# Keys stacked right after the convolution, the last normalization taken one sample at a time, and the second sample's queries placed by transfers

**Trace summary.** How to read it: one execution, slowest core, us unless ns; L and a number is a source line. 1 busy time by engine, 2 the same in 40 slices (tenths; PEclk the granted TensorE clock), 3 DMA queues, 4 the chain that set the end, 5 groups by cost and what they waited for, 6 DMA issues and landing times.

```text
span 157.5 us, 3836 instructions; the slowest of 8 cores (154.1 to 157.5 us)
## 1 busy us (share of the span) xinstructions
PE 134.8 (86%) x1054; PEld 99.2 (63%) x1054; DVE 108.9 (69%) x234; ACT 96.7 (61%) x190; POOL 73.2 (46%) x120
## 2 busy tenths in 40 slices
PE   5999999787999999999771746997999997899771
PEld 4776775586988999999551334753344332778661
DVE  3826455638454699999996624799677986965962
ACT  5774972379565999653003240368978999856850
POOL 3055169779564799995069200234222410101740
PEclk9999999999999999999997585599999999999998
DMA  3999978920543655601413110000000000000001
GB/s 120 223 303 315 319 264 297 341 79 4 173 126 100 192 178 149 189 3 44 111 23 69 69 54 2 0 4 0 0 6 2 0 4 2 4 0 0 0 2 67
DMA packets 6377, 15.12 MB, mean 96 GB/s; under 512 B 742, under 2 KB 2037, under 8 KB 6005
## 3 DMA queue, kind: packets, MB, share of 16 engines
q1 hardware_dynamic: 6357, 14.88, 31.1%
HBM read 14.21 MB, written 0.67 MB: 94 GB/s over the span
## 4 chain that ended last, share of the span: by engine, by line
PE 58%; DMA 10%; SPq 8%; ACT 8%; issue 7%; DVE 6%; DVEq 1%; ACTq 0%
PE bank L1186 12%; DMA kz<-att_k_dram 7%; PE bank L1293 6%; PE bank L1224 6%; PE bank L1318 4%; PE bank L1097 4%; PE bank L1340 4%; PE bank L1278 3%; SPq L428 3%; PE bank L1076 2%; DMA att_k_dram<-kpart 2%; PE bank L1095 2%; PE bank L1077 2%; ACT work L714 2%; SPq L328 2%
## 5 line engine op out<-in xcount | busy, mean ns | idle before, releaser
L486 POOL TENSOR_TENSOR w_low<-w_raw,w_high 128x512 fp32r<-128x512 f32 x18 | 23.6, 1314 | 11.6 <-ACT w_high L585 11.6
L989 DVE TENSOR_REDUCE mx<-bank 128x2 f32<-128x512 f32 x32 | 21.1, 687 | 10.0 <-PE bank L1293 9.7
L1186 PE MATMUL bank<-x_high,w_high 128*128 128x256 f32 x72 | 23.1, 321 | 1.0 <-DVE y L864 1.0
L1186 PE MATMUL bank<-x_high,w_low 128*128 128x256 f32 x72 | 20.4, 284 | 0.0
L1186 PE MATMUL bank<-x_low,w_high 128*128 128x256 f32 x72 | 20.3, 283 | 0.0
L1224 PE MATMUL bank<-w_raw,y 128*128 128x256 f32 x72 | 18.5, 381 | 0.8 <-DVE y L864 0.5
L714 ACT ACTIVATE work<-bank 128x512 f32<-128x512 f32 x32 | 17.3, 601 | 2.1 <-PE bank L1318 1.5
L1076 PE MATMUL bank<-warm 128*128 128x256 bf16 x63 | 16.2, 297 | 1.6 <-DVE warm L765 1.6
L1293 PE MATMUL bank<-kz,qs 128*128 128x512 bf16 x32 | 13.4, 436 | 3.5 <-DMA kz<-att_k_dram 3.5
L1077 PE MATMUL bank<-warm 128*128 128x256 bf16 x63 | 16.2, 296 | 0.0
L1186 PEld LDWEIGHTS bank<-x_high,w_high 128*128 128x128 f32 x72 | 13.7, 191 | 1.9 <-issue 1.5
(11 more groups left out here) (193 smaller groups left out, 317.9 us busy)
## 6 DMA issues: line engine op xcount, KB each, us to landing
w_raw<-in_experts SPq DMA_DIRECT2D x18, 384.0 KB, 3.4
front<-in_toeplitz SPq DMA_DIRECT2D x8, 256.0 KB, 6.4
front<-in_w_fc SPq DMA_DIRECT2D x1, 1024.0 KB, 4.8
front<-in_w_proj SPq DMA_DIRECT2D x1, 1024.0 KB, 8.4
pick_q<-in_pick_q SPq DMA_DIRECT2D x1, 576.0 KB, 10.3
att_k_dram<-kpart SPq DMA_DIRECT2D x3, 128.0 KB, 2.7
kz<-att_k_dram SPq DMA_DIRECT2D x2, 192.0 KB
ctx_t<-in_ctx_t SPq DMA_DIRECT2D x1, 256.0 KB, 3.3
```

The costliest lines, as they stand in the source:

```text
L486: nc.gpsimd.tensor_tensor(w_low[:, s, :], w_raw[:, j % WR, 0:WU], w_high[:, s, :].bitcast(F32), ALU.subtract).then_inc(w_low_ok, 1)
L989: nc.vector.tensor_reduce(mx[:, u, i % KB, :, i // KB], bank[:, g % 3, :].rearrange("p (e s) -> p e s", e=2), AX_X, ALU.max).then_inc(redu ...
L1186: mm = nc.tensor.matmul(o, w[:, j % WS, c], xs[:, k, :], start=(k == 0 and n == 0), stop=(k == KB - 1 and n == 2))
```

**Starting point.**

| what | us |
|---|---|
| time, median of 3 (range) | 158.95 (158.22 to 159.63) |
| the profiled execution: its time, and its span on the slowest core | 159.29, 157.5 |
| spans of the 8 cores | 154.1 to 157.5 |
| busy: TensorE, VectorE, ScalarE, GpSimd | 134.8, 108.9, 96.7, 73.2 |
| row maxima, 32 reductions on VectorE | 21.1, 687 ns each |
| exponentials, 32 on ScalarE | 17.3, 601 ns each |
| ternary scaling, 4 operations on GpSimd | 7.5, 1906 ns each |
| weights of one expert, from issue to landing (median of 18) | 3.4 |
| the keys' spill, from issue to landing (median of 3) | 2.7 |
| one issue of the keys' stack on the queue engine, by the chain | 0.49 to 0.82 |

**Task.**

```python
x = x + conv_attention(ctx, ctx, layernorm(x), ssm_kernel, D, 8)   # a causal convolution over L = 256 of k*v, 16 heads of 8 channels
x = x + experts(layernorm(x), ...)       # 16 routed experts (top 2 by sigmoid), 2 shared; every expert: w2(gelu(x g + gb) * (x w1 + b1)) + b2
x = x + attention(layernorm(x), ctx, mask, mask, Wq, bq, Wk, bk, Wv, bv)
x = x + w2 @ rms_norm(relu(w1 @ x) ** 2)   # w1, w2: ternary weights, scaled by the mean of |w| over groups of 64

def attention(target, source, target_mask, source_mask, Wq, bq, Wk, bk, Wv, bv):
    q = (Wq @ target + bq).reshape(b, 16, 8, t)
    k = (Wk @ source + bk).reshape(b, 16, 8, s)
    v = (Wv @ source + bv).reshape(b, 16, 8, s)
    dot = einsum('bhdt,bhds->bhts', q, k) / sqrt(8)
    mask = target_mask[:, :, :, None] * source_mask[:, :, None, :]
    dot = mask * dot - (1 - mask) * 1e6
    amap = softmax(dot, axis=-1) * mask
    return einsum('bhts,bhds->bhdt', amap, v).reshape(b, 128, t)
```

**Modification.**

- **Keys.** VectorE makes the masked keys in one operation before the first block's sum is added, and the parts follow at once (they were made between experts, the last at expert 13). The queue engine waits for the parts right behind the transfers of the last block's weights, spills and stacks them, and asks for experts 7 to 17 between and after this and the mask rows. The stack is 12 transfers of 64 KB, one a slot, in place of 6.
- **Samples.** After the last expert the first sample is added and its statistics are taken before the second is added. VectorE makes all parts of the queries, one sample after the other (ScalarE made two of three). The square root's table is loaded while the last expert runs, and the exponential's right after the roots.
- **Queries.** Only the first sample is placed by TensorE and ScalarE. The second goes to DRAM in 3 transfers and back in 12, which its first maxima wait for.
- **Order.** GpSimd's ternary scaling stands between the negations of the maxima instead of ahead of them; the other ternary steps stand one or two experts earlier; fewer filler matmuls stand ahead of the query projection.

```diff
...
 PLACED_FIRST = 5
-STACKS = B * PAIRS
+STACKS = PAIRS
 PLACE_BANK = tuple(3 + i for i in range(PLACED_FIRST)) + tuple(3 + i % 4 for i in range(STACKS - PLACED_FIRST))
-PLACES = {AHEAD - STACKS + i: divmod(i, PAIRS) for i in range(PLACED_FIRST, STACKS)}
-NEGATED_FIRST = 4
+PLACES = {2 * i - 7: i for i in range(PLACED_FIRST, STACKS)}
...
@@ -318,17 +318,16 @@
         for n in range(3):
             q.dma_start(dram[n].rearrange("c a l -> a c l"), parts[:, n, :]).then_inc(spilled, DMA)
 
-    def stack(q, dram, stacked):
-
-        for e in range(2):
-            for at, n in RUNS:
-                step = SLOTS_K[at + 1] - SLOTS_K[at] if n > 1 else 0
-                start = dram[SLOTS_K[at], 0, PAIRS * e]
-                src = bass.AP(start.tensor, start.offset, [[step * HD * H * BL, n], [H * BL, HD], [1, PAIRS * BL]])
-                q.dma_start(kz[SR * e + HD * at:SR * e + HD * (at + n), e], src).then_inc(stacked, DMA)
+    def stack(q, dram, e, stacked):
+
+        for slot in range(NSLOT):
+            start = dram[SLOTS_K[slot], 0, PAIRS * e]
+            src = bass.AP(start.tensor, start.offset, [[H * BL, HD], [1, PAIRS * BL]])
+            at = SR * e + HD * slot
+            q.dma_start(kz[at:at + HD, e], src).then_inc(stacked, DMA)
 
...
@@ -416,18 +415,28 @@
             for j in range(WS, WR):
                 weights_load(j)
             sp.wait_ge(convolved, CONV_PAIRS)
-            sp.dma_start(t_raw[:, 0, :].rearrange("p (n d) -> p n d", d=L), a["w_fc"]).then_inc(t_in, DMA)
-            sp.dma_start(t_raw[:, 1, :].rearrange("p (n h) -> p n h", h=HID), a["w_proj"]).then_inc(t_in, DMA)
+            sp.dma_start(t_raw[:, 0, :].rearrange("p (n d) -> p n d", d=L), a["w_fc"]).then_inc(t_in[0], DMA)
+            sp.dma_start(t_raw[:, 1, :].rearrange("p (n h) -> p n h", h=HID), a["w_proj"]).then_inc(t_in[1], DMA)
             sp.dma_start(pick_q[:, :, :, :].bitcast(U16), a["pick_q"]).then_inc(pick_in, DMA)
 
-            for j in range(WR, NE):
+            sp.wait_ge(k_parts, 1)
+            spill(sp, kpart, att_k_dram, k_spilled)
+            sp.wait_ge(k_spilled, SPILLED)
+            sp.wait_ge(kz_clear, 2)
+            stack(sp, att_k_dram, 0, k_stacked)
+            weights_load(WR)
+            stack(sp, att_k_dram, 1, k_stacked)
+            for j in range(WR + 1, WR + 3):
                 weights_load(j)
+
             sp.wait_ge(aug_step, AUG_STEPS)
             for t, slots in enumerate((SLOTS_Q, SLOTS_K)):
                 for s in range(NSLOT):
                     sp.dma_start(aug_dram[:, t, 1 + s], aug[:, t, 1 + slots[s], :]).then_inc(aug_out, DMA)
             sp.dma_start(aug_dram[:, 1, 0], aug[:, 1, 0, :]).then_inc(aug_out, DMA)
-            sp.wait_ge(kz_clear, 2)
+            for j in range(WR + 3, WR + 5):
+                weights_load(j)
+
             sp.wait_ge(aug_out, (2 * NSLOT + 1) * DMA)
             sp.wait_ge(cleared, 1)
             for b in range(B):
@@ -436,16 +445,22 @@
                         mask = aug_dram[b, t, 1]
                         src = bass.AP(mask.tensor, mask.offset, [[L, NSLOT], [0, PAIRS], [1, L]])
                         sp.dma_start(rows[MASK_AT[e]:MASK_AT[e] + NSLOT, :, L * b:L * b + L], src).then_inc(aug_in, DMA)
+                weights_load(WR + 5 + b)
             for e in range(2):
                 ones = aug_dram[0, 1, 0]
                 at = MAX_AT + PARTS * e
                 sp.dma_start(kz[at:at + PARTS, e, :, :], bass.AP(ones.tensor, ones.offset, [[0, PARTS], [0, B * PAIRS], [1, L]])).then_inc(aug_in, DMA)
-
-            sp.wait_ge(k_parts, 1)
-            spill(sp, kpart, att_k_dram, k_spilled)
-            sp.wait_ge(k_spilled, SPILLED)
-            stack(sp, att_k_dram, k_stacked)
-
+            for j in range(WR + 7, NE):
+                weights_load(j)
+
+            sp.wait_ge(q_parts, 2)
+            for part in range(3):
+                sp.dma_start(att_q_dram[part].rearrange("c a l -> a c l"), qpart[:, part, L:BL]).then_inc(q_spilled, DMA)
+            sp.wait_ge(q_spilled, SPILLED)
+            for e in range(2):
+                for slot in range(NSLOT):
+                    at = SR * e + HD * slot
+                    sp.dma_start(qs[at:at + HD, :, L:BL], att_q_dram[SLOTS_Q[slot], :, PAIRS * e:PAIRS * e + PAIRS]).then_inc(q2_in, DMA)
             for b in range(B):
                 sp.wait_ge(outed, b + 1)
...
@@ -493,6 +508,10 @@
             for j in range(1, WS):
                 weights_low(j)
 
+            pool.wait_ge(d_added, 1)
+            pool.wait_ge(k_high, 1)
+            nc.gpsimd.tensor_tensor(rest[:, 1, :], qkf[:, :], kpart[:, 0, :], ALU.subtract).then_inc(k_rest, 1)
+
...
 
-            pool.wait_ge(mask_in, DMA)
-            pool.wait_ge(k_biased, 1)
-            nc.gpsimd.tensor_tensor(qkf[:, :], qkf[:, :], mask_all[:, :], ALU.mult).then_inc(kf_ok, 1)
-
+            pool.wait_ge(k_mid, 1)
+            pool.wait_ge(k_rest, 1)
+            nc.gpsimd.tensor_tensor(kpart[:, 2, :], rest[:, 1, :], kpart[:, 1, :], ALU.subtract).then_inc(k_parts, 1)
             for b in range(B):
...
-                if j == 11:
-
-                    pool.wait_ge(k_high, 1)
-                    nc.gpsimd.tensor_tensor(rest[:, 1, :], qkf[:, :], kpart[:, 0, :], ALU.subtract).then_inc(k_rest, 1)
-                if j == 13:
-                    pool.wait_ge(k_mid, 1)
-                    pool.wait_ge(k_rest, 1)
-                    nc.gpsimd.tensor_tensor(kpart[:, 2, :], rest[:, 1, :], kpart[:, 1, :], ALU.subtract).then_inc(k_parts, 1)
             for n, j in enumerate(HELPED):
                 if j + 5 >= NE:
                     add_scaled(n)
 
-            pool.wait_ge(t_step, T_STEPS - 4)
-            for m in range(2):
-                for half in range(2):
-                    by_group, scale = t_piece(m, half, 2)[2], t_piece(m, half, 2)[4]
-                    nc.gpsimd.tensor_tensor(by_group, by_group, over_groups(scale), ALU.mult).then_inc(t_scaled, 1)
+            def scale_ternary(m, half):
+
+                by_group, scale = t_piece(m, half, 2)[2], t_piece(m, half, 2)[4]
+                nc.gpsimd.tensor_tensor(by_group, by_group, over_groups(scale), ALU.mult).then_inc(t_scaled, 1)
...
@@ -563,6 +572,10 @@
                 nc.gpsimd.tensor_copy(parts[1], mrest[:, u]).then_inc(negated, 1)
                 pool.wait_ge(negated, 5 * u + 4)
                 nc.gpsimd.tensor_tensor(parts[2], mrest[:, u], parts[1], ALU.subtract).then_inc(negated, 1)
+                if u == 0:
+                    pool.wait_ge(t_step, T_STEPS - 4)
+                if u < 4:
+                    scale_ternary(*divmod(u, 2))
 
...
             clear(qs[MAX_AT:P].rearrange("p a l -> p (a l)").bitcast(F32), cleared)
-            act.wait_ge(kv_done, 1)
-            nc.scalar.activation(qkf[:, :], bank[:, KEY_BANK, :], ACT.Identity, bias=bqk[:, 1:2]).then_inc(k_biased, 1)
+            act.wait_ge(kf_ok, 1)
+            nc.scalar.copy(kpart[:, 0, :], qkf[:, :]).then_inc(k_high, 1)
...
 
+            act.wait_ge(k_rest, 1)
+            nc.scalar.copy(kpart[:, 1, :], rest[:, 1, :]).then_inc(k_mid, 1)
             act.wait_ge(logged, 1)
...
-                    act.wait_ge(t_in, 2 * DMA)
                     m, n = divmod(j - 2, T_PIECES)
+                    act.wait_ge(t_in[m], DMA)
                     cols = slice(NW // T_PIECES * n, NW // T_PIECES * (n + 1))
                     nc.scalar.copy(t_w[:, m, cols], t_raw[:, m, cols]).then_inc(t_rounded, 1)
-                if j == 6:
-
-                    act.wait_ge(kf_ok, 1)
-                    nc.scalar.copy(kpart[:, 0, :], qkf[:, :]).then_inc(k_high, 1)
-                if j == 8:
-                    act.wait_ge(k_rest, 1)
-                    nc.scalar.copy(kpart[:, 1, :], rest[:, 1, :]).then_inc(k_mid, 1)
+                if j + 3 == NE:
+                    act.wait_ge(table_ok, 2)
+                    nc.scalar.activation(table[:, :], epsc[:, :], ACT.Sqrt).then_inc(table_ok, 1)
...
             for b in range(B):
                 norm_root(act, 2, b)
-            for b in range(B):
-                act.wait_ge(qf_ok, b + 1)
-                nc.scalar.copy(qpart[:, 0, L * b:L * b + L], qkf[:, L * b:L * b + L]).then_inc(q_high, 1)
-            for b in range(B):
-                act.wait_ge(q_rest, b + 1)
-                nc.scalar.copy(qpart[:, 1, L * b:L * b + L], rest[:, 0, L * b:L * b + L]).then_inc(q_mid, 1)
-
-            def stack_pair(b, n):
-
-                act.wait_ge(q_placed, PAIRS * b + n + 1)
-                nc.scalar.copy(qs[0:2 * SR, n, L * b:L * b + L], bank[0:2 * SR, PLACE_BANK[PAIRS * b + n], 0:L]).then_inc(q_stacked, 1)
+            act.wait_ge(table_ok, 3)
+            nc.scalar.activation(table[:, :], epsc[:, :], ACT.Exp).then_inc(table_ok, 1)
+
+            def stack_pair(n):
+
+                act.wait_ge(q_placed, n + 1)
+                nc.scalar.copy(qs[0:2 * SR, n, 0:L], bank[0:2 * SR, PLACE_BANK[n], 0:L]).then_inc(q_stacked, 1)
 
...
```

(148 more changed lines are left out.)

33 lines of the change are left out of this document (16 added, 17 removed).

**Forecast.** After the experts, the slower of keys and query chain was taken to bound: 158.95 - 8.3 gain + 2 (second sample's queries) + 2 (late expert weights) = 154.6, said as 154.0 us for the clock, range 150 to 158.

**Outcome.** The kernel now needs 6.0% more time.

The changed kernel takes 169.19 us (median of 4, 168.46 to 170.82); the kernel before takes 159.29 us beside it. The ratio is 1.060, with a 95% interval of 1.049 to 1.071: slower by 6%. In some executions, whatever the kernel, the cores of a die show a lower granted clock and the time is some per cent longer (161.16 us among the four of the second experiment is one); ratios leave them out. The profiled execution took 168.46 us, with a span of 166.7 us on its slowest core and 164.4 to 166.7 us on the eight.

The account below looks back on a forecast made before the run.

Parts of the forecast that it names:

- the way to the first exponential: From the last expert to the first exponential: shorter waits and query chain, table load and placing, gross gain 8.3 us.
- the wait for keys: Before the first maxima: TensorE idle 3.46 us because keys are spilled late; goes with keys in place early.
- two table loads: Between last expert and first exponential: square root's and exponential's table loads, 1.28 us each, leave the path.
- a slow normalization: In the query chain: normalization beside GpSimd's scaling takes 1.54 us where the first block's takes 0.4 us.
- one sample's statistics: In the query chain: the first sample no longer waits for the second's statistics, about 0.8 us.
- half of the placing: Before the first exponential: half of the placing of queries goes, which adds about 0.5 us.
- the clock: Slow-clock stretch to 102 us: part may vanish with the idle time, taking the sum from 154.6 to 154.0 us.
- The second sample's queries: In the attention: spill, 12 issues and landing put them in place at 102 to 103 us, costing about 2 us.
- the delay of the expert weights: In the experts: expert 7's weights asked for near 47 us instead of 39, 8 and 10 equally late; 2 us lost.
- The prediction's own strongest way to the other side: On the queue engine: slow stack holds up weights, experts stall 6 and 5 us, time 162 us; slower given 0.12.

Follow-up runs that it names:

- the second experiment: Changed kernel with the last block's order put back and all expert weights asked for before mask rows and keys: median 154.29 us.

**Why the time came out on the other side.**

The prediction was wrong: it said 154.0 us and faster, and the kernel took 169.19 us where the kernel before took 159.29.

**The main cause.** Two parts of the change cost more than its gain. First, the key and mask transfers stand ahead of the expert weights in the queue engine's program, so ScalarE waited for weights. In the profiled executions the experts grew by 12.5 us, as much as the way to the first exponential had gained (12.4 us). With all expert weights asked for first (and the last block's order put back), the kernel took 154.29 us (four executions, no interval) instead of the 163.48 us that the last block alone gives. Second, the new order at the start of the last block: with it alone put back the changed kernel took 163.48 us instead of 169.19. The first is worth 9.2 us of time and the second 5.7, together 14.9; without either the kernel is 5 us faster than before. With the keys then asked for right behind the last weights it took 152.63 us, 0.957 of before (0.950 to 0.964).

**The gain was under-sized.** The prediction took 8.3 us from the way to the first exponential: the wait for keys, two table loads, a slow normalization, one sample's statistics, half of the placing. The trace bears it out where it can be read singly: TensorE's wait for keys (3.46 us) and both table loads (1.28 us each) are off the path, and the normalization takes 0.41 us in place of 1.54. (The wait for keys was the slowest core's; on the others of before it was 0 to 2.15 us.) Counted from the last expert's matmuls the way went from 29.9 to 17.5 us, 12.4 us less. A likely part of the 4.1 us beyond the sum is the clock, to which the forecast gave 0.6 us: the granted clock, 0.50 to 0.92 in the stretches from 84 to 104 us before, was 1.00, and the first three maxima matmuls took 0.81 us in place of 1.44. No run takes the parts of this gain apart.

**The second sample's queries cost what was forecast.** The prediction gave back 2 us for placing them by transfers; TensorE waited 1.56 us. They were in place at 110.6 us, 10.5 us after their first transfer.

**The step that failed: the delay of the expert weights.** The prediction saw that expert 7's weights would be asked for late (it said 47 us; it was 44.90) and put the loss of the experts at 2 us; it was 12.5. Two readings made it small. It gave each load the usual 3.4 us to land, and it read the deadline off TensorE (50.25 us, expert 7's first products). But ScalarE, an engine in order, stands at expert 7's split at 43.34 us, 3.7 us after the issue, and has expert 5's GELU behind it; the deadline was on ScalarE, not on TensorE. The loads of experts 7 and 8 took 5.7 and 9.0 us, and ScalarE waited 7.20 and 5.08 us for them. The prediction's own strongest way to the other side, a stack that holds up the weights for 6 and 5 us and a time of 162 us, is what happened to the experts; it had gone into the 0.12 for slower. The evidence was in a figure that the sum used for something else: the stack of before landed 11.34 us after its last issue, with the transfer engines busy for a share of 0.10 to 0.15 in the last 7 us. With the stack's 12 transfers cut from 64 KB to 512 bytes each (and the last block's order put back), loads landed in 3.9 us (median) instead of 8.2 and the experts ended 7.1 us earlier, so its bytes did hold up the weights behind them. The other 5.1 us to the 79.8 us of the kernel that asks for all weights first stayed. They come with what else stands in front of the weights: the spill with its wait (38.36 to 42.20 us), and the issues of stack and mask rows; no run takes these apart. Even there ScalarE waited 4.77 us for expert 7, whose load took only 3.3 us from its issue at 44.45: that wait comes from the late issue against a deadline read off the wrong engine, not from the bytes.

The Trainium skill, page "DMA: Bandwidth & Descriptors", section "Why a DMA increments its semaphore by 16 and not by 1", says that a transfer runs on the largest number of engines up to 16 that divides the slowest dimension of each of its two access patterns, on this kind of queue the lowest-numbered ones. By that rule the largest transfers of the old stack, with an outer dimension of 3 on one side and 24 partitions on the other, ran on 3 engines, and a slot of 8 rows runs on 8 now. The trace agrees in so far as the engines' share was 0.10 at 40 GB/s in the last stretch of the old stack, and 0.37 to 0.59 at 66 to 82 GB/s where the new one ran behind the last weights. The section "Queues, rings and completion order" of the same page of the Trainium skill says that on each engine descriptors are consumed in ring order. Weights spread over all 16 engines would then land only when those behind the stack are through. The 9.0 us of expert 8, and the 3.9 us with the small stack, fit that, though no run here shows single engines.

**What the prediction left out: the order of the last block.** The sum has no term for anything behind the first exponential but the second sample's queries. The diff moved the first sample's normalization behind the second sample's fold on VectorE (the operations that divide that sample's attention output by the sums and add it to `x`), while TensorE's program still had that sample's transposes ahead of the ternary weights' transposes. One late operation then held 32 transposes, four copies of about 1 us, the second root and the filler behind them, 7.4 us in the profiled executions. With that order alone put back the kernel took 163.48 us instead of 169.19, 5.7 us less. Its lines are a few in a long diff; a check of each engine's order against the other engines' orders would have found it.

**What to carry to other kernels.**

On one queue engine a transfer asked for early stood in front of everything asked for later. Before moving one ahead of a prefetch stream, count how far ahead that stream is asked for (here ScalarE took expert 7's weights 3.7 us after their issue, and a load of before landed in 3.4 us, by the median) and look at how long the moved transfer itself takes to land (11.34 us for the old stack), not at its size alone. With the same keys asked for right behind the last weights, and the last block's order put back, the experts were no longer held up and the kernel took 152.63 us, where 159.61 was measured beside it for before.

When one engine's order is changed, look at what waits in the programs of the others for the operation that moved back: an in-order engine that waits for it holds unrelated work. And a stage that gets shorter at the cost of the stage ahead of it shows no difference at the event behind both (the first exponential, 108.52 and 108.55 us), so cut the span at several events before naming a cause.

**What was not expected of the hardware.**

- The stack of 12 transfers to 8 partitions each, alone, was only a little faster than that of 6: for 768 KB, from its first issue to the first maxima that waited for it, 12.7 us (80.30 to 92.97, slowest core of the kernel that asks for all weights first) against 15.2 (80.61 to 95.82, slowest core of before), although its busy share is higher. By stretches, first the old stack in the kernel before, then the new one in the kernel that stacks the keys behind the last weights, its second line with the mask rows' small writes (the last three columns are granted clock, share of the 16 transfer engines and GB/s):

```profile
...
88.00:92.00 4.00, 3.60 (x16) 2.61 (x17) 2.22 (x6) 1.54 (x4) 0.00 (x0) 0.56 0.15 61
92.00:95.50 3.50, 0.36 (x4) 0.10 (x1) 0.00 (x0) 1.46 (x5) 0.00 (x0) 0.92 0.10 40
...
```

```profile
...
70.00:74.00 4.00, 4.00 (x31) 3.78 (x30) 3.90 (x7) 1.90 (x4) 2.89 (x3) 1.00 0.37 66
74.00:78.00 4.00, 3.16 (x19) 2.31 (x18) 3.90 (x9) 1.81 (x3) 0.00 (x0) 1.00 0.59 82
...
```

  What bounds it was not tested.
- With the stack and weights on the way the transfer engines were busy for a share of 0.80 and 1.06 at 136 and 130 GB/s; the same engines move 320 GB/s at 0.90 when the large weight tensors are read (23 to 30 us of before).
- Starved matmuls are then slow as well: after the waits for experts 7 and 8, with TensorE busy for 3.62 of the 12 us from 50 to 62, the four matmuls of the next third product took 2.04 us in place of 1.03. The granted clock was 0.50 there (60.3 to 62.4 us), the lower of its two levels, 1.2 GHz, so a stall costs more than its length.
